# Feeding the expert stages of a transformer kernel: order of the scan's directions, routing in two halves, first slots loaded ahead

### Which function is being tuned?

```python
x = x + 0.5 * ffn(layernorm(x))
x = x + attention(layernorm(x))
x = x + 0.5 * ffn(layernorm(x))
x = x + 0.5 * moe(layernorm(x))
x = x + bidirectional_mamba2(layernorm(x))      # 0.5 * (forward + backward)
x = x + 0.5 * moe(layernorm(x))

# moe: 8 experts, top 2, F=448, capacity int(1024 * 2 / 8 * 1.25) = 320 tokens for an expert and batch
pos = cumsum(one_hot(top_k_idx))                # place of a token in its expert's list, token by token
keep = pos <= capacity
y = sum over its experts of prob * (silu(x @ w1[e]) * (x @ w3[e])) @ w2[e]

# mamba2 (each direction): a scan over the 1024 tokens of a batch
h = h * exp(dt * A) + dt * x_t * B_t ;  y_t = h . C_t
y = y * silu(z) ; y = y * rsqrt(mean(y * y) + 1e-5) * norm_w ;  out = y @ Wo.T
```

### What does the change do?

- The slots of expert unit 0 are loaded at the end of the first stage into a buffer that both stages have; in the second stage VectorE takes them before the norm of the group of four tiles that comes last, and the feed-forward work of the last 512 tokens is spread over units 1 and 2.
- The scan runs batch 1 backward, then batch 1 forward. The mean square of the last unit's first 512 tokens is taken in its step 6, and its first four tiles are projected and added in steps 6 and 7; the other four follow in expert unit 16.
- Batch 1's second routing is made in two halves of 512 tokens, scattered before the results of units 16 and 18 are sent; before, the sixteen scatters stood ahead of those of unit 18. Routing 2 (second half of batch 1, first time) is scattered in one run of eight ahead of unit 2's results.
- The norms of the last two groups take their root on VectorE (`invert`), not on ScalarE.

```diff
@@ -245,6 +245,7 @@
...
+        nc.vector.memset(core.moe.first_slots[64:P, core.moe.FULL, :], 0.0).then_inc(core.moe.tail_clear, 1)
...
@@ -819,11 +820,12 @@
                 for g in range(HGROUPS, len(a.FETCHES)):
                     a.load(sp, g)
                     a.shift_rows(sp, g)
-                    if g == HGROUPS + 1:
+                    if g == HGROUPS + 3:
                         setup.sync_late(sp)
                         setup.clear(sp, range(3, 4))
                 sp.wait_ge(moe.cleared, 16 * 2 * 2 * B)
-                sp.wait_ge(moe.scattered[0], 16 * TOPK * TPB)
+                moe.load(sp, 0)
+                sp.wait_ge(moe.slots_in[0], 32)
 
             @block.gpsimd
             def _(pool):
...
@@ -1201,7 +1203,7 @@
     PROB, TOKEN, FIRST, ROW = D, D + E_, D + E_ + 1, D + E_ + 2
     NOWHERE = float(16 * T)
 
-    ROUTINGS = [(0, 0, TPB), (1, 0, GROUP), (1, GROUP, TPB), (2, 0, TPB), (3, 0, TPB)]
+    ROUTINGS = [(0, 0, TPB), (1, 0, GROUP), (1, GROUP, TPB), (2, 0, TPB), (3, 0, GROUP), (3, GROUP, TPB)]
     RING = 3
...
@@ -1396,15 +1402,15 @@
         r, e = u // E_, u % E_
         if e == 0:
             sp.wait_ge(self.scattered[r % B], 16 * TOPK * TPB * (r // B + 1))
-        if u == 0:
-            sp.wait_ge(self.tail_clear, 1)
+        if u < 2:
+            sp.wait_ge(self.tail_clear, u + 1)
         if u >= self.RING:
             sp.wait_ge(self.turned, u - self.RING + 1)
             sp.wait_ge(self.sent, u - self.RING + 1)
-        src, r0 = self.slots[r], e * CAP
-        sp.dma_start(self.xs[:, u % self.RING, 0:self.FULL, :], src[r0:r0 + self.FULL * P, :].rearrange("(s p) d -> p s d", p=P))\
+        src, r0, into = self.slots[r], e * CAP, self.first_slots if u == 0 else self.xs[u % self.RING]
+        sp.dma_start(into[:, 0:self.FULL, :], src[r0:r0 + self.FULL * P, :].rearrange("(s p) d -> p s d", p=P))\
           .then_inc(self.slots_in[u % self.RING], 16)
-        sp.dma_start(self.xs[0:self.REST, u % self.RING, self.FULL, :], src[r0 + self.FULL * P:r0 + CAP, :])\
+        sp.dma_start(into[0:self.REST, self.FULL, :], src[r0 + self.FULL * P:r0 + CAP, :])\
           .then_inc(self.slots_in[u % self.RING], 16)
...
+
+    UNITS = [(0, 0), (1, 0), (1, 1), (0, 1)]
+    SCALES = [(0, 0, TPB), (1, 0, TPB), (2, 0, TPB), (3, 0, GROUP), (3, GROUP, TPB)]
     NC = TPB
     N = len(UNITS) * NC
     PIECES = 6
     LOG_TERMS = 8
     PARTS_OUT = [range(0, 3), range(3, 6), range(6, 8)]
+    LAST_PARTS = [range(0, 3), range(3, 4), range(4, 7), range(7, 8)]
+    OUTS = 3 * len(PARTS_OUT) + len(LAST_PARTS)
 
     PIECES_AT = [(0,), (1,), (2,), (3,), (), (4,), (5,), ()]
     GATES_AT = 6
...
-    def deviation(self, act, u):
-        act.wait_ge(self.ss_read, u + 1)
-        if u >= 1:
-            act.wait_ge(self.rms_done, u)
-        self.core.nc.scalar.activation(self.std[:], self.var[:], ACT.Sqrt, bias=self.core.eps[:]).then_inc(self.std_done, 1)
+    def variance(self, dve, k):
+        u, lo, hi = self.SCALES[k]
+        dve.wait_ge(self.ss_done, self.NC * u + hi)
+        if k >= 1:
+            dve.wait_ge(self.std_done, k)
+        self.core.nc.vector.tensor_scalar(self.var[:, lo:hi], self.ps_o[:, 3 * D + lo:3 * D + hi], 1.0 / DIN, None, ALU.mult).then_inc(self.ss_read, 1)
+
+    def deviation(self, act, k):
+        u, lo, hi = self.SCALES[k]
+        act.wait_ge(self.ss_read, k + 1)
...
+    def parts(self, u):
+        return self.LAST_PARTS if u == 3 else self.PARTS_OUT
+
+    def scale_of(self, u, part):
+        return 4 if u == 3 and part >= 2 else u
 
     def output(self, pe, u, part):
-        parts = len(self.PARTS_OUT)
-        pe.wait_ge(self.gate_done, self.NC * (u + 1))
-        pe.wait_ge(self.ss_read, u + 1)
-        if u or part:
-            pe.wait_ge(self.out_read, parts * u + part)
-        for q, j in enumerate(self.PARTS_OUT[part]):
+        before, tiles = len(self.PARTS_OUT) * u + part, self.parts(u)[part]
+        pe.wait_ge(self.gate_done, self.NC * u + tiles[-1] + 1 if u == 3 else self.NC * (u + 1))
+        pe.wait_ge(self.ss_read, self.scale_of(u, part) + 1)
+        if before:
+            pe.wait_ge(self.out_read, before)
+        for q, j in enumerate(tiles):
             for c in range(2):
                 ins = self.core.nc.tensor.matmul(self.ps_o[:, q * D:(q + 1) * D], self.z[:, u % 2, c, j * P:(j + 1) * P],
...
         nc, core, (di, b) = self.core.nc, self.core, self.UNITS[u]
-        if part == 0:
-            dve.wait_ge(self.std_done, u + 1)
-            nc.vector.reciprocal(self.rstd[:], self.std[:]).then_inc(self.rms_done, 1)
-            dve.wait_ge(self.rms_done, u + 1)
-            ch.step(nc.vector.tensor_scalar(self.rstd[:], self.rstd[:], 0.5, None, ALU.mult))
+        k = self.scale_of(u, part)
+        if part == 0 or (u == 3 and part == 2):
+            _, lo, hi = self.SCALES[k]
+            dve.wait_ge(self.std_done, k + 1)
+            nc.vector.reciprocal(self.rstd[:, lo:hi], self.std[:, lo:hi]).then_inc(self.rms_done, 1)
+            dve.wait_ge(self.rms_done, k + 1)
+            ch.step(nc.vector.tensor_scalar(self.rstd[:, lo:hi], self.rstd[:, lo:hi], 0.5, None, ALU.mult))
             ch.wait()
...
-            dve.wait_ge(self.out_read, len(self.PARTS_OUT) * (u + 1))
+        if u == 3 or part == len(self.PARTS_OUT) - 1:
+            dve.wait_ge(self.out_read, len(self.PARTS_OUT) * u + part + 1)
 
...
 
-                        if u == 2 and c < 2:
-                            ffn.output(pe, c)
-                        if u == 3 and c == 1:
+                        if u == 0 and c == 2:
+                            norm.turn(pe, 14)
+                        if u == 0 and c == 3:
+                            ffn.project(pe)
+                        if u == 2 and c == 3:
+                            for half in range(2):
+                                ffn.output(pe, half)
+                        if u == 3 and c == 3:
                             norm.turn(pe, 15)
-                        if u == 5 and c == 0:
+                        if u == 4 and c == 0:
+                            pe.wait_ge(norm.ready, 16)
+                            moe.logits(pe, 2)
+                        if u == 4 and c == 3:
                             moe.counts(pe, 2)
                         if u == 11 and c == 1:
                             norm.turn(pe, 16)
...
                     if g >= 2:
-                        mamba.squares(pe, g - 2, 0 if u == 0 else PARTS_OUT * (u - 1) + min(max(i - 3, 0), PARTS_OUT))
+                        mamba.squares(pe, g - 2, (0 if u == 0 else PARTS_OUT * (u - 1) + min(max(i - 3, 0), PARTS_OUT)) + (u == 3 and i == 7))
                     if u >= 1 and i in (3, 4, 5):
                         mamba.output(pe, u - 1, i - 3)
+                    if u == 3 and i >= 6:
+                        mamba.output(pe, u, i - 6)
                     if u + 1 < UNITS and i == mamba.GATES_AT:
                         mamba.project(pe, u + 1, 5)
...
                 for g in (N - 2, N - 1):
-                    mamba.squares(pe, g, PARTS_OUT * (UNITS - 1))
-                mamba.output(pe, UNITS - 1, 0)
+                    mamba.squares(pe, g, PARTS_OUT * (UNITS - 1) + 2)
                 moe.turn(pe, HALF)
...
-                        if u == HALF and c in (1, 3):
-                            mamba.output(pe, UNITS - 1, (c + 1) // 2)
+                        if u == HALF and c in (0, 3):
+                            mamba.output(pe, UNITS - 1, 2 + c // 3)
+                        if u == HALF and c == 2:
+                            norm.turn(pe, 22)
+                        if u == HALF + 1 and c == 0:
+                            pe.wait_ge(norm.ready, 23)
+                            moe.logits(pe, 4)
+                        if u == HALF + 1 and c == 2:
+                            norm.turn(pe, 23)
                         if u == HALF + 1 and c == 3:
-                            norm.turn(pe, 22)
-                            norm.turn(pe, 23)
-                        if u == HALF + 2 and c == 1:
+                            moe.counts(pe, 4)
+                        if u == HALF + 2 and c == 0:
                             pe.wait_ge(norm.ready, 24)
-                            moe.logits(pe, 4)
-                        if u == HALF + 3 and c == 0:
-                            moe.counts(pe, 4)
+                            moe.logits(pe, 5)
+                        if u == HALF + 2 and c == 3:
+                            moe.counts(pe, 5)
                 moe.turn_back(pe, 2 * HALF - 2)
...
-                    moe.load(sp, u)
+                    if u:
+                        moe.load(sp, u)
                     if u in (E_ + 3, HALF + E_ + 4):
                         moe.fetch(sp, u // E_ - 1)
...
             def _(pool):
+                moe.scatter(pool, 1, 0, 4)
                 ffn.base(pool)
-                for n in range(0, TOPK * GROUP, 2):
-                    pool.wait_ge(moe.gated, 1 + n // 2)
```

(172 more changed lines are left out.)

4 lines of the change are left out of this document (1 added, 3 removed).

### Where does the old version spend its time?

How to read it: one execution, slowest core, us unless ns; L and a number is a source line. 1 busy time by engine, 2 the same in 40 slices (tenths; PEclk the granted TensorE clock), 3 DMA queues, 4 the chain that set the end, 5 groups by cost and what they waited for, 6 DMA issues and landing times.

```text
span 910.9 us, 13615 instructions
## 1 busy us (share of the span) xinstructions
PE 744.4 (82%) x4308; PEld 397.9 (44%) x4308; DVE 506.7 (56%) x1464; ACT 554.5 (61%) x957; POOL 322.3 (35%) x346
## 2 busy tenths in 40 slices
PE   2599999988799887796989797998988967749981
PEld 1332222211123124453555465676766755426650
DVE  7777533126455646651467389796897826313341
ACT  4368987988688784342366876958867425214440
POOL 4070003201000333344322556573763820643343
PEclk9999999999799898897999898998999979969996
DMA  4046751659201201111210010000000110211312
GB/s 122 1 179 166 151 125 32 231 193 262 84 1 49 72 26 47 32 38 44 73 39 20 24 47 1 1 1 1 1 1 1 36 40 16 62 41 43 86 50 88
DMA packets 63372, 57.55 MB, mean 63 GB/s; under 512 B 8260, under 2 KB 51385, under 8 KB 63040
## 3 DMA queue, kind: packets, MB, share of 16 engines
q1 hardware_dynamic: 57888, 47.84, 19.0%
q0 software_dynamic: 5120, 8.68, 2.9%
q10 hardware_dynamic: 288, 0.10, 0.0%
HBM read 28.64 MB, written 29.05 MB: 63 GB/s over the span
## 4 chain that ended last, share of the span: by engine, by line
PE 29%; DVE 11%; issue 7%; ACT 5%; POOL 5%; another core or an unknown queue 3%; DMA 1%; POOLq 0%; DVEq 0%; SPq 0%; ACTq 0%
PE ps_main L1461 11%; PE ps_main L1491 7%; PE ps_side L1775 2%; DVE mb_act L1811 2%; PE ps_main L1422 1%; POOL moe_slots L1388 1%; PE ps_main L1457 1%; POOL mb_z L1987 1%; DVE moe_hid L1486 1%; POOL mb_y_in L1985 1%; PE ps_main L1843 1%; PE ps_main L1532 1%; DVE mb_y_in L1975 1%; PE ps_main L2033 1%
## 5 line engine op out<-in xcount | busy, mean ns | idle before, releaser
L646 ACT ACTIVATE attn_p<-attn_ps 128x1024 f32<-128x1024 f32 x256 | 241.8, 1042 | 46.6 <-PE attn_ps L661 38.9
L1461 PE MATMUL ps_main<-moe_xsT,moe_w 128*128 128x320 f32 x384 | 131.7, 473 | 23.3 <-issue 14.1
L661 PE MATMUL attn_ps<-attn_p,attn_v 128*32 128x512 f32 x1024 | 140.9, 622 | 6.7 <-issue 6.5
L1471 ACT ACTIVATE moe_act_h<-ps_main 128x320 f32<-128x320 f32 (+1 forms) x128 | 55.2, 434 | 127.8 <-PE ps_main L1461 62.9
L1486 DVE TENSOR_TENSOR moe_hid<-moe_act_h,ps_main 128x320 f32<-128x320 f32 (+1 forms) x128 | 61.9, 485 | 127.2 <-PE ps_main L1461 49.2
L639 PE MATMUL attn_ps<-attn_q_rows,attn_k_rows 64*128 64x512 bf16 x448 | 85.5, 396 | 19.1 <-DMA attn_k_rows<-attn_k_parts 8.8
L1461 PEld LDWEIGHTS ps_main<-moe_xsT,moe_w 128*128 128x128 f32 x384 | 71.5, 202 | 59.8 <-issue 40.4
L1559 POOL DMA_INDIRECT moe_rows<-moe_y,moe_dest x48 | 46.1, 961 | 128.0 <-ACT moe_y L1552 101.9
L1388 POOL DMA_INDIRECT moe_slots<-rows,moe_scatter_at x64 | 64.4, 1007 | 57.9 <-ACT attn_p L646 26.8
L639 PEld LDWEIGHTS attn_ps<-attn_q_rows,attn_k_rows 64*128 64x128 bf16 x448 | 20.2, 93 | 143.5 <-ACT attn_p L646 113.8
L1491 PE MATMUL ps_main<-moe_hid,moe_w 128*128 128x320 f32 (+1 forms) x256 | 74.5, 459 | 4.1 <-DVE moe_hid L1486 4.0
(11 more groups left out here) (232 smaller groups left out, 1356.0 us busy)
## 6 DMA issues: line engine op xcount, KB each, us to landing
moe_slots<-zeros SPq DMA_DIRECT2D x4, 1380.0 KB, 13.4
attn_q_rows<-attn_q_parts SPq DMA_DIRECT2D x36, 128.0 KB
attn_k_rows<-attn_k_parts SPq DMA_DIRECT2D x36, 128.0 KB
moe_w<-in_w SPq DMA_DIRECT2D x3, 1536.0 KB, 11.4
moe_xs<-moe_slots SPq DMA_DIRECT2D x32, 138.0 KB
moe_rows<-zeros SPq DMA_DIRECT2D x4, 1024.0 KB, 14.8
moe_back<-moe_rows SPq DMA_DIRECT2D x16, 256.0 KB, 2.9
attn_q_parts<-attn_parts SPq DMA_DIRECT2D x4, 768.0 KB, 4.0
```

What stands on the lines that cost most here:

```text
L646: self.core.nc.scalar.activation(self.p[:, w % self.PB, :, :].rearrange("p a n -> p (a n)"), self.ps_s[:, w % self.SB, :, :].rearrange("p ...
L661: ins = self.core.nc.tensor.matmul(self.ps_av[32 * i:32 * i + 32, :], self.v[:, b * TPB + kt, HGROUPS * i + m, :], self.p[:, w % self.PB, ...
L1461: self.core.nc.tensor.matmul(ps[:, w % 2, 0:CAP], wt[:, e, c * P:(c + 1) * P], self.xsT[:, u % 2, :], start=True, stop=True).then_inc(self ...
L1471: self.core.nc.scalar.activation(self.act_h[into, w % 2, :], self.ps_h1[rows, w % 2, 0:CAP], ACT.Silu).then_inc(self.silu_done, 1)
```

### How long did it take before?

| what | value |
|---|---|
| median of 3 runs | 913.85 us (912.47 to 914.9) |
| the profiled execution | 912.68 us, span 910.9 us |
| PE busy | 744.4 us, 82% |
| ACT busy | 554.5 us, 61% |
| DVE busy | 506.7 us, 56% |
| POOL busy | 322.3 us, 35% |
| mean clock granted to TensorE | 0.933 |

### Did it help?

Change in run time: -3.0%.

The changed kernel takes 886.38 us as the median of four runs (884.11 to 891.44), beside 914.38 us for the kernel before on the same chip (912.47 to 915.54): ratio 0.9703, 95% interval 0.9656 to 0.9751, about 28 us less. The profiled execution took 887.68 us, with a span of 885.9 us. PE is busy for 746.0 us (744.4 before), so TensorE's work is the same and its idle time went down.

A forecast was written before the change was run, and what follows sets the result against it. At three places TensorE is released late, its own work not setting the pace; -3 (expert stage start) - 4 + 1.5 (scan end) - 11 (last routing) = -16.5 us, so 897 us, range 887 to 908.

The forecast's parts named there:

- Start of the second stage: Start of the expert stage: slots already in SBUF and their copy put first, first expert matmul near 347 not 351.77; -3 us.
- End of the scan: Projections of 2.90 and 1.53 us behind the scan: four of eight tiles move into its last two steps; about -4 us, +1.5 against.
- the 1.5 us put against it: At the scan's end: cost of one more ScalarE switch to Sqrt and back, and of the adds inside the scan; +1.5 us.
- Routing of the last batch: 788 to 812 us, 17.4 us idle during GpSimd's seventeen indirect DMAs: sixteen scatters become two runs of eight; -11 us.
- The clock that was counted on: Routing of the last batch: the clock falls to 0.57 there; some of it was counted within the -11 us.
- The strongest way to the other side: Last scan unit's last steps 4 us longer, two scatter runs stalling engines 10 us each; about 917 us.

### Why was the prediction wrong in size?

The forecast was 897 us, with a range of 887 to 908; measured were 886.38 us, 28 us under the kernel before where 16.5 had been summed, and just under the range. The prediction said that the change acts at three places. It acts at a fourth, and the largest single cause lies there; of the three terms in the sum one was right, one was right for another reason than the one given, and one was larger than its edit alone measured.

- **The main cause, which the prediction left out: SyncE's queue in the first stage.** The diff moves the issue of the second stage's weights and the clearing of two lists from behind the second to behind the fourth fetch of batch 1's attention rows. Before, TensorE waited 8.84 us, until 232.97 us, for attention keys queued behind those transfers. With this one edit made alone in the kernel before, the time fell to 904.59 us, ratio 0.9894 (0.9853 to 0.9934), 9.7 us of the 28, and the attention step with the wait from 26.6 to 16.0 us; with it undone in the changed kernel the wait came back, 10.3 us long, though the time of 890.51 us, with an interval that overlaps the change's, shows only about 5 us of it. The sum never looked at this hunk, though the trace before had a wait of 8.84 us behind its very transfers: a term put at nothing. The Trainium skill (DMA: Bandwidth & Descriptors, "Queues, rings and completion order") says that each DMA engine takes the descriptors of a ring in order; the trace is in line with it, since the last clearing, issued at 211.98 us, took 15.8 us to land, and the keys issued behind it came at 232.97 us.
- **Start of the second stage, forecast -3 us, was right.** With the first slots loaded ahead it took 4.14 us and not 7.80 from the attention's last copy to the first unit's slots. A further 2.3 us came up to unit 8, where the feed-forward work is spread over more chunks. In the first stage, where it is spread anew too, one attention step took 16.0 us and not 18.6 and a later one 18.2 and not 16.8, about 1.3 us less in all. Neither was in the sum, and no run tested either alone.
- **End of the scan, forecast -4 + 1.5 us, came out near its sum, but not for the reason given.** The sum said that taking a projection of 2.90 us from behind the scan would save it. It saved nothing there: the first slots of batch 0 can be loaded only when the last scatter, at the scan's end, has landed, and before the change that load ran beside the projection. After the change TensorE waits 3.49 us for it, at a clock of 0.50. The stretch over the scan took 305.9 us where it had taken 304.1, which is no more than profiles of the same program differ (303.9 to 306.0 us after, 304.1 to 305.3 before), so neither the gain nor the 1.5 us put against it shows there. What was gained came later: in the changed kernel with the sixteen scatters kept in one run, units 16 to 21 took 38.8 us and not 42.6 (42.6 to 44.1 in four profiles of the kernel before and its versions). The diff takes half of the last projections and adds, and part of the norms, out of these units; that this is the reason is argued, not tested. That the sum came near is luck.
- **Routing of the last batch, forecast -11 us, was right in its mechanism and larger than the timed runs show.** The hole in TensorE's work between 788 and 812 us does come from GpSimd's run of indirect DMAs: without the sixteen scatters the kernel before took 893.17 us, 18.8 us less. The split left two waits of 6.29 and 5.22 us in the chain, where the kernel before had 22.0 us of them. With the sixteen put back in one run the changed kernel took 889.18 us, a ratio 0.0051 higher, or 4.7 us, with intervals that overlap; in the profiles the stretch from unit 16 to 23 took 72.9 us with one run and 67.7 and 62.5 us with two. So splitting, with the pacing that came with it, is worth 5 us, perhaps 10, and this is less sure than the queue's share. The clock that was counted on did not come back in this stretch: 0.86 of full speed was granted there before, 0.83 after.
- **The strongest way to the other side**, two holes of 10 us each and scan steps 4 us longer, did not come about: the two holes came, but at 6.29 and 5.22 us, and the stretch with the scan grew by no more than profiles of one program differ.

In the profiles, the stretches add up: -11.6 us in the first stage, -3.7 at the start of the second, -2.3 to unit 8, +1.8 over the scan, -9.4 from unit 16 to 23, 25 us in all, beside 28 us in the timed medians. The parts behind the scan vary by about 5 us from run to run with the same program, so how the -9.4 us there divide between the routing in two halves and the rest is less sure than the 9.7 us of the queue.

### What carries over to other kernels?

Read every hunk of a diff against the longest waits of the profile, not against its title: here a moved index of two steps in a queue of loads was worth a third of the gain. Bulk transfers that nobody needs soon belong behind the last fetch that somebody waits for. And before counting a removed piece of work as saved, look at what ran beside it: here a wait for a load took its place. A wait can also go by more than one name in a profile: when one kind of row shrinks, look whether another grew.

### What did the runs show of the hardware?

The semaphore updates of TensorE come late while GpSimd issues indirect DMAs without a gap. In the kernel before, three transposes recorded until 793.28 us were seen by VectorE at 807.09 us, during a run of 22 issues, one about every 1.28 us; an update of VectorE in the same stretch came 0.01 us after its end. It does not hang on the bytes: with the scatters bounded so that hardly a row was written the kernel took 914.38 us, ratio 0.9993 (0.9971 to 1.0015), and TensorE was still busy only 7.22 of 24 us. It does hang on the issues: with the scatters left out TensorE was busy 25.51 of 26 us. The length of the run counts too: with 22 issues in a row the chain had about 22 us of such waits, in the kernel before and in the changed kernel with all scatters in one run, and with the scatters in two runs of eight, of which the longest row of issues was eleven, 11.5 us. With the scatters paced one by one the first of the two holes did not come (TensorE was busy 18.50 of 19 us there), but where twelve issues followed each other without a gap, transposes recorded until 771.08 us were seen at 779.37. What in the chip delays them is open. The Trainium skill (DMA: Bandwidth & Descriptors, "SWDGE vs HWDGE vs iDMA") says that GpSimd writes these descriptors into rings in SBUF; no run here shows whether that has to do with TensorE's updates.

The long hole also cost clock: the clock granted in 797 to 812 us of the kernel before was 0.57 of full speed, close to the lower of its two levels (1.2 of 2.4 GHz), after TensorE had been busy for 4.65 of the 9 us before it. In the two shorter holes of the changed kernel the granted clock was 1.00, and 0.86 between them.
